# Causal attention's first pass: the mask of diagonal slots with several heads moves from TensorE products to VectorE

**Profile.** The page is one execution under the profiler, slowest core; times in us unless marked ns, Lnnn a source line. Parts: engine busy times, 40 slices in busy tenths (PEclk is TensorE's granted clock), DMA queues, the critical chain, the costliest instruction groups (busy, mean ns, idle before and its releaser), DMA issues. The chain is left out here.

```text
span 4051.5 us, 59853 instructions
## 1 busy us (share of the span) xinstructions
PE 3685.3 (91%) x19604; PEld 1769.1 (44%) x19604; DVE 2796.6 (69%) x7007; ACT 2072.7 (51%) x3717; POOL 895.6 (22%) x801
## 2 busy tenths in 40 slices
PE   7999977999979989998979999689999799899988
PEld 5333334333335555555543333343333455555555
DVE  2998866998856643665349987769987666436644
ACT  3366643466656641565125667334667566316641
POOL 2001015001024322332220010150010333213322
PEclk8899988899989999999989999889999899999999
DMA  4222002222020010100032220022220200110000
GB/s 94 38 33 33 1 3 52 36 33 33 1 66 6 1 54 6 28 1 6 21 75 33 33 33 2 2 56 32 33 33 1 66 6 1 54 28 6 1 11 26
DMA packets 129571, 109.04 MB, mean 27 GB/s; under 512 B 40884, under 2 KB 122332, under 8 KB 128220
## 3 DMA queue, kind: packets, MB, share of 16 engines
q1 hardware_dynamic: 129256, 105.12, 12.9%
HBM read 41.15 MB, written 4.19 MB: 11 GB/s over the span
## 5 line engine op out<-in xcount | busy, mean ns | idle before, releaser
L737 ACT ACTIVATE probs<-banks 128x1024 f32<-128x1024 f32 (+3 forms) x1280 | 1084.3, 894 | 677.6 <-PE banks L705 673.5
L776 DVE TENSOR_REDUCE chunk_max<-banks 128x1 f32<-128x512 f32 (+2 forms) x1728 | 1100.3, 684 | 113.3 <-PE banks L663 90.6
L663 PE MATMUL banks<-stack_k,stack_q 96*128 96x512 bf16 (+3 forms) x2560 | 791.0, 363 | 40.1 <-DVE chunk_max L776 21.1
L705 PE MATMUL banks<-stack_q,stack_k 99*128 99x512 bf16 (+3 forms) x2560 | 644.4, 351 | 6.8 <-ACT probs L737 3.0
L682 PE MATMUL banks<-probs,values 128*17 128x512 f32 (+3 forms) x5120 | 595.0, 537 | 8.1 <-ACT probs L737 5.3
L663 PEld LDWEIGHTS banks<-stack_k,stack_q 96*128 96x128 bf16 x2560 | 238.0, 99 | 693.8 <-DVE chunk_max L776 408.7
L630 POOL TENSOR_SCALAR_AFFINE_SELECT probs<-probs 128x512 f32<-128x512 f32 x256 | 164.2, 641 | 1658.6 <-ACT probs L737 1657.5
L1336 ACT ACTIVATE probs_l<-probs_l,nmax 128x256 f32<-128x256 f32 x512 | 255.9, 500 | 342.7 <-DVE nmax L1459 341.2
L1213 PE MATMUL banks<-wqkv,hT 128*128 128x512 f32 x768 | 357.4, 603 | 2.6 <-issue 2.6
L771 DVE CUSTOM_DVE_ANT_0 masked_scores<-banks,wide_mask 128x384 f32<-128x384 f32 (+1 forms) x512 | 304.4, 619 | 53.3 <-PE banks L663 49.1
L705 PEld LDWEIGHTS banks<-stack_q,stack_k 99*128 99x128 bf16 x2560 | 237.7, 99 | 233.2 <-ACT probs L737 39.8
(11 more groups left out here) (190 smaller groups left out, 4790.1 us busy)
## 6 DMA issues: line engine op xcount, KB each, us to landing
stack_q<-parts SPq DMA_DIRECT2D x384, 64.0 KB, 2.4
stack_k<-parts SPq DMA_DIRECT2D x384, 64.0 KB, 2.4
xpos<-in_c_xpos SPq DMA_DIRECT2D x4, 2048.0 KB, 8.0
wqkv<-in_L_ffn_wqkv SPq DMA_DIRECT2D x12, 512.0 KB, 14.0
w<-in_L_ffn_w SPq DMA_DIRECT2D x16, 320.0 KB, 3.3
x_tok<-in_L_attn_x SPq DMA_DIRECT2D x8, 512.0 KB, 5.8
rope<-in_c_rope SPq DMA_DIRECT2D x2, 2048.0 KB, 8.7
hs_f<-x_mid SPq DMA_DIRECT2D x16, 256.0 KB
```

Of the source, the lines that this page charges most:

```text
L663: ins = pe.matmul(out, sq[0:KS, c, j0 + j, i * P:(i + 1) * P], sk[0:KS, cc, j0 + j, 0:width], start=True, stop=not (diag and heads > 1), s ...
L705: ins = pe.matmul(ps[:, SCORE + j, off:CH], keys, sq[0:KS + PARTS, c, j, off:CH], start=True, stop=True, skip_group_check=True)
L737: act.activation(probs[:, s % 2, 2 * half:2 * half + 2, off:CH], ps[:, SCORE + 2 * half:SCORE + 2 * half + 2, off:CH], ACT.Exp)\
L776: dve.tensor_reduce(chunk_max[:, n % 2, j:j + heads, i, cc], bank[:, 0:heads * width].rearrange("p (h n) -> p h n", h=heads), AX.X, ALU.ma ...
```

**Old kernel.**

- time, median of 3 (lowest to highest): 4049.13 us (4045.39 to 4050.89)
- profiled execution: time, span: 4053.28 us, 4051.5 us
- PE busy (matmul): 3685.3 us, 91% of the span
- DVE busy (VectorE): 2796.6 us, 69%
- ACT busy (ScalarE): 2072.7 us, 51%
- first-pass score products (line 663): 2560
- mask products (line 666): 512
- plain maxima (line 776): 1728
- masked maxima (line 771): 512

**Reference program.**

```python
q = (x @ Wq).reshape(b, t, h, d) * scale
k = (x @ Wk).reshape(b, t, h, d) * scale
v = (x @ Wv).reshape(b, t, h, d)
dot = jnp.einsum('bqhd,bkhd->bhqk', q, k)
dot = jnp.where(causal[None, None], dot, -jnp.inf)
attn = jax.nn.softmax(dot, axis=-1)
out = jnp.einsum('bhqk,bkhd->bhqd', attn, v).reshape(b, t, h * d)
return out @ Wo
```

**Patch.** The mask products on TensorE for diagonal slots of two and four heads are left out. Those slots join the list `MASKED`, and VectorE handles them as it did the one-head diagonal slots, by one masked add with maximum for each head; the last of a slot frees the bank.

```diff
-MASKED = [m for m, (n, what) in enumerate(SLOTS) if len(what) == 4 and what[1] == 1 and what[3] == ITEMS[n][1]]
+MASKED = [m for m, (n, what) in enumerate(SLOTS) if len(what) == 4 and what[3] == ITEMS[n][1]]
...
                     for j in range(heads):
                         out = bank[:, j * width:(j + 1) * width]
                         ins = pe.matmul(out, sq[0:KS, c, j0 + j, i * P:(i + 1) * P], sk[0:KS, cc, j0 + j, 0:width],
-                                        start=True, stop=not (diag and heads > 1), skip_group_check=True)
-                        if diag and heads > 1:
-                            ins = pe.matmul(out[:, width - P:width], identb[:, :], k["mask_qk"][:, :], start=False,
-                                            stop=True, skip_group_check=True)
+                                        start=True, stop=True, skip_group_check=True)
                     ins.then_inc(S["scored"], 1)
...
-                        dve.tensor_tensor_reduce(out=unread[:, at % 2, 0:width], in0=bank[:, 0:width],
-                                                 in1=wide_mask[:, CH - width:CH], scale=1.0, scalar=-3e38, op0=ALU.add,
-                                                 op1=ALU.max, accum_out=chunk_max[:, n % 2, j, i, cc:cc + 1])\
-                            .then_inc(S["bank_read"], 1)
+                        for h in range(heads):
+                            own = slice(h * width, (h + 1) * width)
+                            ins = dve.tensor_tensor_reduce(out=unread[:, at % 2, own], in0=bank[:, own],
+                                                           in1=wide_mask[:, CH - width:CH], scale=1.0, scalar=-3e38,
+                                                           op0=ALU.add, op1=ALU.max,
+                                                           accum_out=chunk_max[:, n % 2, j + h, i, cc:cc + 1])
+                        ins.then_inc(S["bank_read"], 1)
```

**Outcome.** The edit hardly moved the run time (-0.16%).

With the change the kernel takes 4043.36 us (median of 20 runs, 4039.72 to 4049.44) against 4050.66 us (20 runs, 4045.39 to 4054.22): ratio 0.9984, 95% interval 0.9978 to 0.9991, or about 6.5 us faster (4 to 9). The profiled execution took 4043.21 us, its span is 4041.4 us. The direction and the range of the prediction held. Of the 15 us forecast, less than half came.

A forecast was written before the change was run, and what follows sets the result against it. TensorE was taken to set the pace in mid-pass (busy 98.03 of 100 us). Of 30 us of removed products, half was kept, 15 us, giving 4034 us, 8 in 10 between 4012 and 4060.

The forecast's parts named there:

- 30 us of mask products: TensorE, diagonal slots of two and four heads: 512 products at 0.06 us removed, nearly all where TensorE has no gaps.
- VectorE's price: Masked reductions in those slots: 0.88 us per four-head slot, 0.70 per two-head slot; 0.36 us more per item, 23 us over 64.
- Waits for banks: Three banks between TensorE and VectorE, most behind the four-head slot: waits take half of TensorE's 30 us, 15 us kept.
- The way to the other side: Narrow masked reductions: fixed cost, slots 1.3 and 0.95 us, VectorE over 75 us more, near 4070 us; slower by over 0.2%: 0.17.

**Why the prediction was half right.**

**The main cause of the measured outcome.** Each of the four runs of `attend` (a pass here, about 447 us) has two parts that answer the change differently. In the rest, from the end of the third item on, TensorE sets the pace, and the pass gets 4.3 us shorter with the mask products gone. In the start, the first 103 us, where the maxima of items 0 to 3 are worked ahead, VectorE sets the pace, and the change costs 2.6 us a pass. Four passes: 17.2 us won, 10.2 lost, 7.0 left; 6.5 by the ratio 0.9984. With the mask products put back on TensorE for items 0 to 3 alone, the start returned from 105.4 to 102.9 us a pass and the kernel came out 11.7 us faster than before (ratio 0.9971), nearly twice the change's own gain.

**The step that failed.** The prediction had 30 us of mask products lie "nearly all of it in the stretch where TensorE has no gaps". A quarter of them, those of items 0 to 3, do not. They run in the start, which shows in the profile of before: VectorE is busy 99 of 102.9 us there (96%), against 280.5 of 344.1 (82%) in the rest, and the granted clock is 0.87 to 0.90 instead of 1.00. Reading one window in mid-pass for the whole pass hid that. So where the sum had a gain, the starts lost 10.2 us. That the measured time still lay in the range was partly luck: the rests gained 17.2 us, more than the 15 forecast for everything, because less than half was lost to waits there and 2.8 us of waiting for a transfer happened to go. This error offset a part of the other.

**VectorE's price was nearly right, its place was not.** 0.36 us more per item was forecast. The four-head slot took 0.85 us (forecast 0.88) and each head of 256 columns 0.345 (0.35), but a plain reduction costs 0.60 us from start to start and not 0.64, so an item costs about 0.43 us more. With VectorE's longer slots alone, the mask products kept, VectorE was busy 1.7 us a pass longer in the start, which grew by 1.5 us, and 4.3 us longer in the rest, which grew by only 0.4: there VectorE has idle time to do it in. The 1.5 us is an average of 1.1, 0.4, 3.8 and 0.6 us; in the third pass, where it was 3.8, the time at half clock also rose, from 20.5 to 30.7 us. So even this part is not VectorE's added work alone.

**Waits for banks were overrated where TensorE leads.** "Half of the 30 us" was to be lost to them. With the mask products left out and VectorE's work as before, the rest gained 5.1 us a pass, and with the whole change 4.3: about 85% was kept. A part of both gains is not the products': TensorE also waits in the rest for the transfer of the maxima rows, on average 0.7 us a pass before the change, 0.5 with the mask products alone left out, and not at all with the whole change. In other variants one such wait was as long as 1.6 us. Without these waits the gains are 4.8 and 3.6 us, and three quarters was kept.

**A term that was missing: the clock.** In the start, removing TensorE's work lengthens the pass by itself. With the mask products left out and VectorE's work as before, the start took 103.6 us instead of 102.9, and it was longer in each of the four passes. Two kernels with the same VectorE work there differed by whether the mask products of items 0 to 3 were issued as well; with them the start took 104.5 us, with 27.8 us of it at half clock, without them 105.4 and 106.3 us in two profiles, with 30.7 and 33.3 us at half clock. The first 20 us of the third pass before (columns: length, then busy us of PE, PEld, DVE, ACT and POOL with their instructions, then PEclk, DMA share and GB/s):

```profile
2109.12:2119.12 10.00, 9.05 (x37) 3.38 (x37) 9.73 (x31) 0.00 (x0) 0.00 (x0) 0.54 0.15 33
2119.12:2129.12 10.00, 9.28 (x31) 2.98 (x29) 9.21 (x21) 2.86 (x3) 0.65 (x1) 0.61 0.01 1
```

and after:

```profile
2101.96:2111.96 10.00, 8.00 (x25) 2.25 (x25) 9.76 (x42) 0.00 (x0) 0.00 (x0) 0.54 0.12 31
2111.96:2121.96 10.00, 8.70 (x23) 2.35 (x21) 9.17 (x31) 2.05 (x2) 0.64 (x1) 0.50 0.01 3
```

TensorE is busy a little less (16.7 us of 20 instead of 18.3), and the granted clock is still 0.50, its 1.2 GHz level, when before it had begun to return to 2.4 GHz. The third pass is the clearest case and not a typical one: half-clock time rose there from 20.5 to 34.1 us, in the other three by 1.8 to 3.4 us. By these runs about 1.5 us of a start's loss comes with VectorE's longer slots and 0.7 to 1.4 us with the missing products. How much of either is the clock stays open: the longer starts have more time at half clock, but no run changed the clock alone.

The Trainium skill's page "TensorE: Matmul & The Clock Gate", in "A second HAM failure mode: psum-queue depth-cycling", describes a like pattern in another kernel: cycling through PSUM banks leaves TensorE with short pauses between groups, and its clock swings between the two levels. The starts here fit it, with 25.2 us at half clock before and 30.7 after; that the pauses are the cause, no run here shows.

**The way to the other side** was a fixed cost of narrow masked reductions, which would have made the four-head slot 1.3 us long and the kernel slower, near 4070 us. At 0.85 us there is no such cost beyond what the slope showed. The Trainium skill's page "VectorE: DVE Perf Modes" gives, in its section on the TRN2 errata, 120 + N cycles at 0.96 GHz for an operation from PSUM to SBUF without a faster mode, an estimate of 0.26 us at 128 columns. One such reduction's own record lasts 0.28 to 0.29 us in the trace, and from one to the next it shows 0.21 us, so the figure is on the high side here for reductions that follow each other without a wait.

**What to carry to other kernels.**

Before pricing work moved from one engine to another, cut the stage where its limits change, and count how many of the moved instructions lie in each part: the same move can win in one and lose in the other, and then belongs only where it wins. A warm-up in which one engine prepares work ahead is the first place to look. Where TensorE is kept waiting and its granted clock is already below 1, taking work off it can lengthen the stretch (here by 0.7 to 1.4 us of 103).

**What the runs showed of the hardware.**

- Masked reductions from PSUM with an accumulator, one after another: 0.21, 0.345, 0.475 and 0.61 us from start to start at 128, 256, 384 and 512 columns, that is about 1.04 ns a column and a fixed part of about 0.08 us. The read of the accumulator (0.08 us) starts together with the next reduction. It adds little: plain reductions of 512 columns, which have no such read, start 0.60 us apart.
- Giving TensorE 32 products more in a start that VectorE paces made it shorter: 104.3 and 104.5 us in two kernels against 105.4 and 106.3.
- Outside the four passes the code is the same in all seven profiles, and that time ranged from 2255.7 to 2266.2 us. A difference of 10 us in one execution says nothing here; the stretches of the passes, which repeat in the rests of the change (339.77 to 339.92 us in all eight), say much more.
